# A recommendation tower on one core: rounds that begin with a group of layer 1, an eleventh split group, and layer 0's relu behind a rounding

**Trace summary.** The page is one execution under the profiler, slowest core; times in us unless marked ns, Lnnn a source line. Parts: engine busy times, 40 slices in busy tenths (PEclk is TensorE's granted clock), DMA queues, the critical chain, the costliest instruction groups (busy, mean ns, idle before and its releaser), DMA issues.

```text
span 513.0 us, 5149 instructions
## 1 busy us (share of the span) xinstructions
PE 481.8 (94%) x1678; PEld 304.6 (59%) x1678; DVE 434.8 (85%) x412; ACT 259.6 (51%) x316; POOL 397.6 (77%) x241
## 2 busy tenths in 40 slices
PE   0488899999999999999999999999999999999996
PEld 0244465656666676665666676566666666566664
DVE  0478898989898998989898998979898997987881
ACT  1142646555546548455555556455555546555441
POOL 5777498989989798979989896979989563737550
PEclk9998999999999999999999999999999999999998
DMA  8688977756656566656676565656656653440000
GB/s 277 203 280 295 386 266 227 263 216 213 235 177 256 194 195 222 249 192 224 232 232 217 169 236 191 234 193 208 234 176 259 199 187 152 146 182 0 1 1 0
DMA packets 35758, 102.86 MB, mean 200 GB/s; under 512 B 6002, under 2 KB 18546, under 8 KB 27411
## 3 DMA queue, kind: packets, MB, share of 16 engines
q1 hardware_dynamic: 31138, 100.78, 54.8%
q0 software_dynamic: 4096, 1.06, 2.4%
q10 hardware_dynamic: 496, 0.69, 0.4%
HBM read 97.26 MB, written 5.24 MB: 200 GB/s over the span
## 4 chain that ended last, share of the span: by engine, by line
PE 86%; POOL 5%; DMA 4%; issue 2%; ACT 2%; SPq 1%; DVE 0%; DVEq 0%; ACTq 0%
PE y L593 39%; PE y L586 14%; PE y L587 14%; PE y L605 14%; POOL xg L380 5%; DMA xb<-xx 2%; DMA xg<-in_table,idx 1%; PE top L644 1%; PE top L622 1%; PE top L638 1%; DMA xx<-xg 1%; PE y L611 1%; PE top L619 1%; ACT zh L410 1%; ACT h L433 0%
## 5 line engine op out<-in xcount | busy, mean ns | idle before, releaser
L387 POOL TENSOR_TENSOR zl<-z,zh 128x1024 fp32r<-128x1024 f32 x108 | 257.7, 2395 | 70.5 <-ACT zh L410 69.4
L496 DVE TENSOR_TENSOR z<-xb,h 128x1024 f32<-128x1024 f32 x209 | 246.6, 1211 | 5.7 <-ACT h L433 3.2
L593 PE MATMUL y<-z,w_whole 128*128 128x512 f32 x512 | 239.4, 595 | 3.0 <-DVE z L496 2.2
L410 ACT ACTIVATE zh<-z 128x1024 fp32r<-128x1024 f32 x113 | 119.6, 1058 | 140.1 <-DVE z L496 131.9
L380 POOL DMA_INDIRECT xg<-in_table,idx x128 | 139.3, 1088 | 28.3 <-issue 26.4
L593 PEld LDWEIGHTS y<-z,w_whole 128*128 128x128 f32 x512 | 96.5, 190 | 82.7 <-issue 71.7
L586 PE MATMUL y<-zh,w_hi 128*128 128x512 f32 x320 | 133.3, 417 | 4.3 <-ACT zh L410 4.3
L605 PE MATMUL y<-zl,w_hi 128*128 128x512 f32 x320 | 129.6, 495 | 0.0
L587 PE MATMUL y<-zh,w_lo 128*128 128x512 f32 x320 | 125.4, 392 | 0.0
L605 PEld LDWEIGHTS y<-zl,w_hi 128*128 128x128 f32 x320 | 60.6, 190 | 45.3 <-issue 37.9
L511 DVE TENSOR_TENSOR zl<-z_psum,zh 128x1024 fp32r<-128x1024 f32 x47 | 57.4, 1222 | 31.2 <-ACT zh L410 31.0
(11 more groups left out here) (48 smaller groups left out, 133.8 us busy)
## 6 DMA issues: line engine op xcount, KB each, us to landing
xb<-xx SPq DMA_DIRECT2D x64, 1024.0 KB, 5.2
xs<-xx SPq DMA_DIRECT2D x31, 512.0 KB, 5.2
xy<-xx SPq DMA_DIRECT2D x32, 256.0 KB, 4.6
xx<-xg SPq DMA_DIRECT2D x31, 128.0 KB
xg<-in_table,idx POOLq DMA_INDIRECT x128, 3.8
z<-in_w_split SPq DMA_DIRECT2D x1, 1280.0 KB, 6.4
wt<-in_wt SPq DMA_DIRECT2D x2, 512.0 KB, 8.8
xx<-xg SPq DMA_DIRECT2D x31, 32.0 KB
```

The lines of the kernel that those rows point to most:

```text
L387: pool.tensor_tensor(zl_of(layer, t, g), z_of(layer, t, g), zh_of(layer, t, g).bitcast(F32), ALU.subtract).then_inc(s_zl_pool, 1)
L410: act.activation(zh_of(layer, t, g), z_of(layer, t, g), ACT.Copy).then_inc(s_zh, 1)
L496: dve.tensor_tensor(z_of(layer, t, g), many, one.unsqueeze(1).broadcast_to([P, GC, N]), ALU.mult).then_inc(s_z, 1)
L593: step = pe.matmul(acc, w_whole[:, n, j, :], zs[:, j, :], start=opens and j == 0, stop=ends and j == GC - 1)
```

**Starting point.**

| what | before |
|---|---|
| median of 3 runs | 516.07 us (514.75 to 516.25) |
| the profiled execution | 514.85 us, span 513.0 us |
| TensorE matmul busy | 481.8 us, 94% |
| VectorE busy | 434.8 us, 85% |
| GpSimd busy | 397.6 us, 77% |
| ScalarE busy | 259.6 us, 51% |
| product z, VectorE | 1211 ns each, 209 of them to SBUF |
| subtraction, VectorE / GpSimd | 1222 ns, 47 of them / 2395 ns, 108 of them |
| rounding from PSUM, ScalarE | 1018 ns |
| relu to h, ScalarE | two of 651 ns a tile and layer |

**Computes.**

```python
e = jnp.stack([tbl_f[ids[:, f]] for f in range(32)], axis=1)      # 512 x 32 x 16
x0 = h = e
for i in range(3):                                               # W_i: 128 x (32 * rows of h)
    z = (x0[:, :, None, :] * h[:, None, :, :]).reshape(B, F * G, E)
    y = jax.nn.relu(jnp.einsum('oc,bce->boe', Ws[i], z) + bs[i][None, :, None])
    if i != 2:
        x_keep, h = (y[:, :64, :], y[:, 64:, :])
    else:
        x_keep, h = (y, y)
    xs.append(x_keep)
z = jnp.sum(jnp.concatenate(xs, axis=1), axis=2)                 # 512 x 256
h = jnp.concatenate([z, dense_ctx], axis=1)                      # 512 x 272
h = jnp.maximum(h @ W_top1 + b_top1, 0.0)
h = jnp.maximum(h @ W_top2 + b_top2, 0.0)
y = h @ W_top3
```

**Patch.** Group 4 of layer 1 becomes a split group, with its z in PSUM and its subtraction on VectorE. A round begins with group 0 of layer 1 and has layer 0's two groups behind it; round 1 keeps the old order. Layer 0's relu moves from one place behind the last group of layer 1 to two. The eight gathers of a round move to other places, so that those at 16, 17 and 0 lie in front of the first subtraction of a round on GpSimd.

```diff
-WHOLE_AT = (1, 4, 7)
-PATTERN = (0, 0, 1, 1, 1, 2, 1, 2, 1, 2, 1, 2, 1, 2, 1, 2, 2, 2)
-FIRST_PATTERNS = {0: (1, 1, 1, 1, 0, 0, 1, 1, 1, 1)}
+WHOLES_OF = {1: (1, 7), 2: (1, 4, 7)}
+PATTERN = (1, 0, 0, 1, 1, 2, 1, 2, 1, 2, 1, 2, 1, 2, 1, 2, 2, 2)
+FIRST_PATTERNS = {0: (1, 1, 1, 1, 0, 0, 1, 1, 1, 1), 1: (0, 0, 1, 1, 1, 2, 1, 2, 1, 2, 1, 2, 1, 2, 1, 2, 2, 2)}
...
-BY_DVE = {(2, 0), (2, 3), (2, 6)}
+BY_DVE = {(2, 0), (1, 4), (2, 3), (2, 6)}
...
+RELU0_BEHIND = 2
...
-GATHER_AT = (0, 2, 4, 6, 8, 12, 14, 16)
+GATHER_AT = (0, 4, 6, 8, 12, 14, 16, 17)
...
 def is_split(layer, g):
-    return layer > 0 and g not in WHOLE_AT
+    return layer > 0 and g not in WHOLES_OF[layer]
...
-    return t if 0 <= t < TILES and place == place_of_last(1, r) + 1 else None
+    return t if 0 <= t < TILES and place == place_of_last(1, r) + RELU0_BEHIND else None
```

**After the run.** Change in run time: +2.4%.

The changed kernel takes 527.18 us (median of 6 runs, 526.1 to 529.41) against 515.41 us of the kernel before beside it (512.65 to 516.88): a ratio of 1.0245, 95% interval 1.022 to 1.027. The medians lie 11.8 us apart, and the ratio comes to 12.6 us; a gain of 4 us was forecast.

The account below looks back on a forecast made before the run. TensorE was taken to bound the steady rounds, with VectorE just keeping up. 516.1 us less 5.3 for TensorE plus 1.3 for the first rounds gave about 512; predicted 512.2 us, range 508.5 to 518.5.

Parts of the forecast that it names:

- That TensorE's work bounds the steady rounds and a split group saves it 0.33 us: Steady rounds: TensorE is full; making group 4 of layer 1 split saves 0.33 us a tile, 5.3 us in all.
- That VectorE's round would be about 28.0 us: VectorE's steady round, with one more subtraction, takes about 28.0 us and stays just inside TensorE's 28.4.
- a wait of 1.83 us: VectorE's wait for ScalarE's rounding before the subtraction at the round's end; it goes away, leaving 26.5 us.
- a subtraction of 1.22: The new VectorE subtraction for group 4 of layer 1 adds 1.22 us a round, making 27.8.
- some 0.2 us for the later relu: Layer 0's relu, now behind ScalarE's rounding, makes the next round's first product on VectorE some 0.2 us late.
- That GpSimd keeps its seven subtractions and eight gathers and so needs no further term: GpSimd keeps seven subtractions and eight gathers a round; the forecast sum has no term for it.
- That the start costs 1 to 1.5 us: In the first rounds, where VectorE still leads, one more subtraction costs 1 to 1.5 us.
- The strongest case for a loss: Five rounded slots make roundings and VectorE subtractions wait 1.8 us a round: 29.5 us rounds, about 527 us; slower 0.19.

**Why the prediction was wrong.**

The main cause of the loss is a wait that the prediction had no term for. VectorE's subtraction of layer 0's remainder, a small instruction once a tile that reads two SBUF operands, meets a GpSimd subtraction that has started 0.33 us before it and is held until that ends: 2.60 us instead of 0.69 in 11 of the 16 tiles, 21.1 us in all. With only one of its operands taken from PSUM instead (a change of what is computed, which shows only the timing), at the same place in the same schedule, it took 0.69 us and the kernel 512.47 us instead of 527.18.

On the spans the loss adds up so: the 14 rounds from layer 1's relu of the second tile to that of the last took 496.41 - 84.98 = 411.4 us, 29.4 each, against 402.5 in the kernel before, which is 8.9 us more; the start took 3.8 us more (84.98 against 81.20) and the end 1.5 us less, together 11.2 us (524.2 against 513.0).

- That TensorE's work bounds the steady rounds and a split group saves it 0.33 us. Right while VectorE keeps up. The same 14 rounds took 483.68 - 81.20 = 402.5 us before, 28.7 each, and 482.06 - 85.37 = 396.7 us with the operand in PSUM, 28.3 each. The forecast said 28.7 and 28.4.
- That VectorE's round would be about 28.0 us. This is the step that failed. The sum itself (less a wait of 1.83 us, more a subtraction of 1.22, and some 0.2 us for the later relu) came out: in the run with the operand in PSUM a round that TensorE does not hold up is 253.64 - 225.66 = 27.98 us, with a wait of 0.19 us at the relu. The working of that 0.2 us did not give it, as 1.0 + 1.3 us against 1.2 + 1.2 would leave the relu 0.1 us early. But the durations were taken over from the old order, as though they belonged to the instruction alone. The new order moved GpSimd's first subtraction beside the remainder, and 27.98 became 29.89 us, above TensorE's mean of 28.3. From there VectorE set the pace, busy for 29.75 of 30 us.
- That GpSimd keeps its seven subtractions and eight gathers and so needs no further term. Its count was right and its place was not looked at. Before the change GpSimd only gathered while VectorE worked on layer 0 with two SBUF operands; the group of layer 1 in front ended that. The move of the gathers did not cure it and was not the cause: with them at their old places the wait went to the remainder's multiplication, the instruction two before it (2.86 us instead of 0.68 in 13 tiles), and the kernel took 529.61 us. In the changed kernel itself that multiplication was held in the last two tiles (2.87 and 2.84 us), where GpSimd has fewer gathers in front of its subtraction; it stayed so with the operand in PSUM, so its cost is still in the 512.47 us and was not tried.
- That the start costs 1 to 1.5 us. Too small: layer 1's relu of the second tile came at 85.37 us with the operand in PSUM against 81.20 before, 4.2 us later; which part of the change costs this was not tried. The rest of the span, behind the last tile's relu, was 1.5 us shorter (27.8 against 29.3 us), which was not forecast; why was not tried. So -5.8 + 4.2 - 1.5 = -3.1 us on the spans, against the forecast -4.
- The strongest case for a loss (slower had a chance of 0.19) named 527 us, which is the measured time, but for another reason: roundings that wait for their five slots and hold every subtraction from PSUM. Those 63 subtractions waited 1.4 us in all; that mechanism did not happen. The round came out near (29.5 us forecast, 29.89 measured) because both put some 1.9 us into a VectorE round that has no room. That the whole kernel agrees is luck: the forecast loss was 15 rounds of 0.8 us more, while 14 rounds cost 8.9 us and the start 3.8.

That the extra subtraction alone is the cause is ruled out: with all eleven split groups kept and the remainder moved two places later, the kernel took 514.66 us against 514.12 before. Nor did a part of the holding make a kernel slower where VectorE had room: with ten split groups in the new order the remainder was held for 9.7 us and the kernel took 514.48 us against 515.71. What the full 21.1 us would cost with ten split groups, no run shows.

The Trainium skill, page "SBUF — State Buffer", section "SBUF: two separate sides", says that VectorE and GpSimd share one pair of SBUF ports as an exclusive lock: a VectorE operation with two SBUF inputs and a GpSimd operation that reads SBUF exclude each other, and the one that starts first keeps it for its whole instruction. The runs agree on each point: 2.60 us instead of 0.69 where GpSimd was first, GpSimd's 2.93 instead of 2.37 where VectorE was first by 0.01 us, and 0.69 beside a running GpSimd subtraction with one input in PSUM.

**What to carry to other kernels.**

When an order changes, lay the timelines of VectorE and GpSimd beside each other and mark every VectorE instruction that reads two SBUF operands; its duration is only its own while no GpSimd subtraction is under way. A small instruction can be the dear one: 0.69 us of work was held for as long as the larger neighbour's 2.4 us. Where such a meeting can't be scheduled away, see whether one operand can lie in PSUM (tried here for its timing only), and see that moving an instruction doesn't hand the wait to the one beside it.

**What the runs showed of the hardware.**

The hold works both ways, and a lead of 0.01 us was enough to decide it: GpSimd 0.33 us ahead held VectorE for 1.9 us, VectorE 0.01 us ahead held GpSimd for 0.55 us. Where VectorE's subtraction or product read one operand in PSUM, it took its usual 0.69 or 1.21 us beside a running GpSimd subtraction.

GpSimd's gathers show something alike, though no run took it apart: in the changed kernel a gather that started 0.18 us behind a product of two SBUF operands (xs by xy) took 1.86 us, one beside a product with h in PSUM 0.96 (the one at 232.19):

```profile
232.19 0.96 POOL L382 DMA_INDIRECT xg<-in_table,idx  x1
233.45 1.86 POOL L382 DMA_INDIRECT xg<-in_table,idx  x1 [0.30 <-issue]
```
